# Second router: tokens streamed past the gate weights on 64x32 tiles, and 32x32 blocks turned on VectorE

## The edit

The logits take the gate weights (64 channels by 8 experts, padded with zeros to 32 columns) as weights and stream 96 tokens past them: for each chunk two halves times four pieces, each on its own 32 rows of PSUM. The result has experts on partitions. VectorE turns it in blocks of 32x32 into `gT` (128x576), `gate` reads 8 of each 32 columns from there, writes the gates into `gw_wide` (zeroed once by GpSimd), and VectorE turns that back into `gT`. TensorE's `turn_all` and the waits on it are gone, and the two PSUM banks of turned gates with them. The gates leave for HBM in eight transfers a group, where there were three.

```diff
-GTILES = NT // GROUPS
-GN = 2 * GTILES
+GN = 2 * NT // GROUPS
...
-    "conv": TAPS * CH, "wg": 2 * EXP, "bg": EXP, "order": EXP, "b1": UNITS, "b2": EXP,
+    "conv": TAPS * CH, "wg": 32, "bg": EXP, "order": EXP, "b1": UNITS, "b2": EXP,
...
-GT_LOGITS, GT_APART, GT_ALL = 1, 9, 18
+GT_LOGITS, GT_APART, GT_ALL = 1, 10, 19
 GATE_PIECES = 4
+GATE_PIECE = BANK // GATE_PIECES
+GATES_OUT = 16 * 2 * GATE_PIECES
...
-LOGIT_BANK = [5, 6]
-TURN_BANK = [6, 7]
+LOGIT_BANK = [4, 6]
...
-        spread 4 0, spread 4 1, warm 2 1, spread 4 2, mix 1, logits 0 0, logits 0 1, mix 1, logits 0 2, mix 7, turn_all 0, spread 3 3, spread 3 4,
+        spread 4 0, spread 4 1, warm 2 1, spread 4 2, mix 1, logits 0 0, logits 0 1, mix 1, logits 0 2, mix 7, spread 3 3, spread 3 4,
         spread 3 5, mix 1, conv 2, mix 2, conv 3, mix 4, center 4 3, center 4 4, mix 2, center 4 5, mix 4, root 4 1, mix 6, spread 4 3, spread 4 4,
-        mix 4, spread 4 5, mix 2, logits 1 0, logits 1 1, logits 1 2, mix 8, turn_all 1, mix 118,
+        mix 4, spread 4 5, mix 2, logits 1 0, logits 1 1, logits 1 2, mix 126,
...
-        gw_flat = yraw[:, 3 * GN * EXP:5 * GN * EXP]
-        gT = yraw[0:96, 5 * GN * EXP:5 * GN * EXP + GCOLS // 3].rearrange("p (q n) -> p q n", q=3)
+        gw_wide = sb("gw_wide", [128, 2 * GCH * GATE_PIECE])
+        gT = sb("gT", [128, 2 * GCH * GATE_PIECE])
...
-                sp.wait_ge(gT_done, 3 * (g + 1))
-                dst = gates_hbm[:, GCOLS * g:GCOLS * (g + 1)].rearrange("e (q k n) -> k e q n", q=3, k=3)
-                for k in range(3):
-                    sp.dma_start(dst[k], gT[32 * k:32 * k + 2 * EXP]).then_inc(gates_out[g], 16)
-                sp.wait_ge(gates_out[g], 48)
+                sp.wait_ge(gT_done, g + 1)
+                for half in range(2):
+                    dst = gates_hbm[EXP * half:EXP * half + EXP, GCOLS * g:GCOLS * (g + 1)].rearrange("e (c k n) -> k e c n", k=GATE_PIECES, n=GATE_PIECE)
+                    for k in range(GATE_PIECES):
+                        src = gT[32 * k:32 * k + EXP, GCH * GATE_PIECE * half:GCH * GATE_PIECE * (half + 1)].rearrange("e (c n) -> e c n", n=GATE_PIECE)
+                        sp.dma_start(dst[k], src).then_inc(gates_out[g], 16)
+                sp.wait_ge(gates_out[g], GATES_OUT)
...
-                if i == 3 and c >= GCH:
-                    pe.wait_ge(gT_done, 3)
...
-                for t in tiles(GCH * g + k):
-                    n = 2 * (t - GTILES * g)
-                    mm = pe.matmul(PS[:, LOGIT_BANK[g], EXP * n:EXP * (n + 2)], N[:, t * TILE:(t + 1) * TILE], L("wg"), start=True, stop=True)
+                for half in range(2):
+                    at = slice(64 * half, 64 * half + 64)
+                    for n in range(GATE_PIECES):
+                        a = (GCH * g + k) * BANK + n * GATE_PIECE
+                        mm = pe.matmul(PS[32 * n:32 * n + 32, LOGIT_BANK[g] + half, k * GATE_PIECE:(k + 1) * GATE_PIECE], L("wg")[at],
+                                       N[at, a:a + GATE_PIECE], start=True, stop=True, skip_group_check=True)
                 if k == GCH - 1:
                     mm.then_inc(lg_mm, 1)
-
-            def turn_all(g):
-
-                pe.wait_ge(gt, GT_ALL * (g + 1))
-                if g == 0:
-                    pe.wait_ge(LN[3]["copied"], NCH)
-                else:
-                    pe.wait_ge(LN[4]["normed"], NCH)
-                for t in range(GTILES):
-                    mm = pe.matmul(PS[32 * (t % 3):32 * (t % 3) + 32, TURN_BANK[g], t // 3 * TILE:(t // 3 + 1) * TILE],
-                                   gw_flat[:, 2 * EXP * t:2 * EXP * (t + 2)], E("ident"), start=True, stop=True, skip_group_check=True)
-                mm.then_inc(gT_mm, 3)
...
-                        pe.wait_ge(gT_done, 3 * GROUPS)
-                        pe.wait_ge(LN[4]["normed"], NCH)
+                        pe.wait_ge(gt, GT_ALL + GT_LOGITS)
...
+            pool.memset(gw_wide[:, :], 0.0).then_inc(wide_zero, 1)
+            pool.wait_ge(wide_zero, 1)
...
-                        ve.wait_ge(gT_mm, 3)
-                    raw = PS[:, LOGIT_BANK[g], 0:GN * EXP].rearrange("p (n e) -> p n e", e=EXP)
+                        ve.wait_ge(gates_out[0], GATES_OUT)
+                    n = GCH * GATE_PIECE
+                    then(ve.transpose(gT[:, :].rearrange("p (h n) -> p h n", h=2), PS[:, LOGIT_BANK[g]:LOGIT_BANK[g] + 2, 0:n]), gt)
+                    assert step[gt.name] == GT_ALL * g + GT_LOGITS
+                    raw = gT[:, :].rearrange("p (n e) -> p n e", e=32)[:, :, 0:EXP]
...
-                    then(ve.tensor_tensor(gw[:, :, :], gw[:, :, :], key[:, :, :], ALU.add), gt)
+                    ve.wait_ge(wide_zero, 1)
+                    then(ve.tensor_tensor(gw_wide[:, :].rearrange("p (n e) -> p n e", e=32)[:, :, 0:EXP], gw[:, :, :], key[:, :, :], ALU.add), gt)
...
-                if g:
-                    ve.wait_ge(gates_out[0], 48)
-                ve.wait_ge(gT_mm, 3 * (g + 1))
-                ve.tensor_copy(gT[:, :, :], PS[0:96, TURN_BANK[g], 0:3 * TILE].rearrange("p (q n) -> p q n", q=3)).then_inc(gT_done, 3)
+                ve.transpose(gT[:, :], gw_wide[:, :]).then_inc(gT_done, 1)
+                ve.wait_ge(gT_done, g + 1)
...
-    wg = np.zeros((2, 64, 2, EXP), np.float32)
-    wg[0, :, 0] = wg[1, :, 1] = v["L1_ffn_Wg"]
+    wg = np.zeros((2, 64, 32), np.float32)
+    wg[:, :, 0:EXP] = v["L1_ffn_Wg"]
...
```

More of the change, by code:

```diff
@@ L21 @@
 NCH = COLS // BANK
-CT = BANK // TILE
 GROUPS = 2
@@ L79, in chunk @@
     return slice(c * BANK, (c + 1) * BANK)
-def tiles(c):
-    return range(CT * c, CT * (c + 1))
 def chunks_for(p):
@@ L371, in build @@
         lg_mm, gt, gt_act = sem("lg_mm"), sem("gt"), sem("gt_act")
-        gT_mm, gT_done = sem("gT_mm"), sem("gT_done")
+        wide_zero, gT_done = sem("wide_zero"), sem("gT_done")
         gates_out = [sem(f"gates_out{g}") for g in range(GROUPS)]
@@ L814, in _ @@
                     "route_picks": route_picks, "weights": weights, "bias": bias, "unread": unread, "warm": warm, "hidden0": hidden0,
-                    "down0": down0, "conv": conv, "logits": logits, "turn_all": turn_all, "hidden": hidden,
+                    "down0": down0, "conv": conv, "logits": logits, "hidden": hidden,
                     "down": down}
```

## The computation

```python
x = x + _L0_conv_ref(_ln_c(x), ...)
t = _to_tokens(x)
t = t + _L0_ffn_ref(_ln_t(t), ...)
x = _from_tokens(t, x)
x = x + _L1_conv_ref(_ln_c(x), L1_conv_w)          # 3x3, 64 to 64 channels
t = _to_tokens(x)
t = t + _L1_ffn_ref(_ln_t(t), L1_ffn_Wg, ...)      # changed: its router

def _L1_ffn_ref(x, Wg, bg, W1, b1, W2, b2):        # x (8, 576, 64), 8 experts, 256 hidden
    xf = x.reshape(-1, D)
    gate_logits = xf @ Wg + bg
    top_w, top_i = jax.lax.top_k(gate_logits, 2)
    top_w = jax.nn.softmax(top_w, axis=-1)
    w_dense = jnp.sum(jax.nn.one_hot(top_i, E, dtype=xf.dtype) * top_w[..., None], axis=1)
    for e in range(E):
        h = jax.nn.gelu(xf @ W1[e] + b1[e], approximate=False)
        out = out + w_dense[:, e:e + 1] * (h @ W2[e] + b2[e])
```

## Baseline

| what | value |
|---|---|
| time, median of 3 runs | 288.06 us (287.61 to 288.07) |
| span of the profiled execution | 284.1 us |
| PE busy | 269.6 us (95%) |
| DVE busy | 157.7 us (56%) |
| ACT busy | 144.0 us (51%) |
| chain that ended last | PE 82%, DVE 9%, issue 3%, ACT 3% |
| granted TensorE clock | 1.000 |

### One profiled run, no edit

The page is one execution under the profiler, slowest core; times in us unless marked ns, Lnnn a source line. Parts: engine busy times, 40 slices in busy tenths (PEclk is TensorE's granted clock), DMA queues, the critical chain, the costliest instruction groups (busy, mean ns, idle before and its releaser), DMA issues.

```text
span 284.1 us, 6438 instructions
## 1 busy us (share of the span) xinstructions
PE 269.6 (95%) x2456; PEld 138.9 (49%) x2456; DVE 157.7 (56%) x363; ACT 144.0 (51%) x231; POOL 34.0 (12%) x75
## 2 busy tenths in 40 slices
PE   8899899999899898999989999999999999999993
PEld 6464333345664456657356434533444444444672
DVE  5576987886753375546735148473344444443444
ACT  3643343535368565056612445265555656666671
POOL 6224546300026100000000000000000000000000
PEclk9999999999999999999999999999999999999999
DMA  7726868670000000000029980000876900800010
GB/s 192 287 50 179 224 201 231 198 268 0 0 2 1 2 1 2 2 0 2 0 41 203 208 156 0 2 0 14 178 157 134 201 0 3 163 24 0 2 40 21
DMA packets 11566, 24.09 MB, mean 85 GB/s; under 512 B 2192, under 2 KB 4400, under 8 KB 11408
## 3 DMA queue, kind: packets, MB, share of 16 engines
q1 hardware_dynamic: 9808, 19.19, 27.5%
q0 software_dynamic: 1328, 3.84, 5.4%
q10 hardware_dynamic: 400, 0.66, 0.8%
HBM read 14.73 MB, written 1.33 MB: 57 GB/s over the span
## 4 chain that ended last, share of the span: by engine, by line
PE 82%; DVE 9%; issue 3%; ACT 3%; DVEq 1%; ACTq 0%
PE PS L785 22%; PE PS L808 22%; PE PS L740 6%; PE PS L615 5%; PE PS L511 5%; PE PS L567 3%; PE PS L545 3%; PE PS L713 2%; PE PS L695 2%; PE PS L519 2%; PE PS L604 2%; DVE h L1141 2%; PE PS L754 2%; PE PS L580 1%; DVE roots L1052 1%
## 5 line engine op out<-in xcount | busy, mean ns | idle before, releaser
L785 PE MATMUL PS<-N,late 64*64 64x512 f32 (+1 forms) x640 | 70.6, 550 | 0.0
L951 ACT ACTIVATE amp<-PS,late 128x1024 f32<-128x1024 f32 (+1 forms) x40 | 39.1, 1025 | 34.4 <-PE PS L785 34.4
L951 ACT ACTIVATE h<-PS,late 128x1024 f32<-128x1024 f32 (+1 forms) x40 | 39.1, 1025 | 29.4 <-PE PS L785 29.4
L785 PEld LDWEIGHTS PS<-N,late 64*64 64x64 f32 x640 | 26.1, 132 | 33.1 <-issue 32.1
L808 PE MATMUL PS<-amp,late 64*64 64x512 f32 (+1 forms) x320 | 35.3, 548 | 0.0
L808 PE MATMUL PS<-h,late 64*64 64x512 f32 (+1 forms) x320 | 35.0, 548 | 0.0
L1316 DVE SCALAR_TENSOR_TENSOR D<-PS,late,moved 128x512 f32<-128x512 f32 (+1 forms) x24 | 14.8, 657 | 28.5 <-PE PS L808 22.9
L1316 DVE SCALAR_TENSOR_TENSOR D<-PS,late,gB_odd 128x512 f32<-128x512 f32 x16 | 11.3, 747 | 28.9 <-PE PS L808 28.9
L1322 DVE TENSOR_TENSOR X<-D,X 128x512 f32<-128x512 f32 (+1 forms) x40 | 25.3, 633 | 2.1
L411 POOL DMA_DIRECT2D moved<-amp x40 | 19.7, 497 | 22.3 <-DMA moved<-amp 12.9
L849 ACT ACTIVATE Q<-PS 128x384 f32<-128x384 f32 x24 | 11.6, 489 | 20.9 <-PE PS L511 20.8
(11 more groups left out here) (154 smaller groups left out, 295.0 us busy)
## 6 DMA issues: line engine op xcount, KB each, us to landing
gB_odd<-gates_hbm SPq DMA_DIRECT2D x4, 1024.0 KB, 13.8
moved<-amp SPq DMA_DIRECT2D x40, 96.0 KB, 3.3
moved<-amp POOLq DMA_DIRECT2D x35, 96.0 KB, 3.0
moved<-gates_hbm SPq DMA_DIRECT2D x4, 512.0 KB, 7.4
moved<-gates_hbm SPq DMA_DIRECT2D x2, 1024.0 KB, 9.8
late<-late_in SPq DMA_DIRECT2D x1, 1852.0 KB, 7.6
moved<-gates_hbm SPq DMA_DIRECT2D x4, 256.0 KB, 5.6
mix<-mix_in SPq DMA_DIRECT2D x1, 897.0 KB, 8.9
```

The costliest lines, as they stand in the source:

```text
L785: mm = pe.matmul(PS[64 * r:64 * r + 64, 2 * ring(n) + half, 0:w], L("w1")[rows, u:u + 64], N[rows, a:a + w], start=True, stop=True, skip_g ...
L951: act.activation(h2[n // 2 % 2][:, 2 * (n % 2):2 * (n % 2) + 2, 0:w], pair(ring(n), w), ACT.Gelu, bias=L("b1")[:, BLOCKS * g + b:BLOCKS * ...
```

## Timing with the edit

Faster: a run takes 1.3% less time than it did.

| | before | changed | ratio, 95% interval |
|---|---|---|---|
| first timing | 288.03 us | 283.96 us (282.76 to 285.54) | 0.9869, 0.983 to 0.9908 |
| timed again, on another chip | 287.46 us (286.10 to 290.69) | 284.00 us (283.64 to 286.87) | 0.9913, 0.9877 to 0.9948 |

The change is faster, by about one per cent. The two intervals allow 2.6 to 4.9 us and 1.5 to 3.5 us. Times of one kernel scatter by 2.8 us and more, so the size of the gain is better read from the stages of the traces; they place 2.8 us.

The account below looks back on a forecast made before the run. The prediction took TensorE as the limit from 133 us on. Gains of 1.9 us in the first group and 0.8 us in the second sum to 2.7 us, giving 285.4 us, range 284.2 to 287.8 us.

Parts of the forecast that it names:

- TensorE sets the pace from 133 us on, and gains there stay: From 133 us on, TensorE is the limit to the end, so the gains of 1.9 + 0.8 us stay.
- The logits save 0.8 us a group: On TensorE, 48 short records a group replace 18 long ones, take about 1.4 us and save about 0.8 us.
- A turn on VectorE costs 0.83 us, by the rate of a copy from PSUM: Two 128x576 turns a group on VectorE, about 0.83 us each, scaled from 0.56 us for a 384-column copy.
- The first group ends 1.9 us earlier, limited by VectorE's gating, with the spread's matmuls already done by then: First group: gating starts 0.8 us earlier, ends about 1.2 us earlier; spread already done gives 0.7 us: 1.9 us.
- In the second group TensorE saves 1.6 us and gives 0.8 back at the bank that VectorE clears: Second group: logits and turn save 0.8 us each; TensorE's down-projection waits for VectorE's bank clearing; 0.8 us stays.
- Eight transfers instead of three make the first multiply with gates late, for a few tenths at most: Gate rows leave in eight transfers, some 1.9 us more issue; the first multiply with gates could cost a few tenths.
- The strongest way to slower, a turn at a third of the copy's rate: VectorE's fp32 turns take 2.5 us, three in series with TensorE, 1.7 us longer each: about 290 us; slower 0.09.

## Afterwards

### Why the prediction was right, and which of its terms were off

The main cause of the gain is that the gates no longer go to TensorE and back. With VectorE turning the gates and the logits left as they were, the kernel took 284.52 us, 0.9921 of the kernel before (0.9897 to 0.9946), and its trace is shorter by 1.63 us in the first group and 0.68 us in the second, 2.3 us together. With the new logits alone it took 287.50 us, 0.9987 (0.9948 to 1.0025): no gain that can be told. Both together are 2.8 us shorter in the traces, where 2.7 us was predicted. The time was predicted at 285.4 us, with 284.2 to 287.8 us as the range, and measured at 283.96 and, again, 284.00 us, 0.2 us below that range; what that comes from is told behind the steps.

- **TensorE sets the pace from 133 us on, and gains there stay.** Right: between the two groups both traces take 34.78 us, and after the second group the distances to the end agree within 0.1 us (90.83 us before, 90.92 us after).
- **The logits save 0.8 us a group.** Mis-sized. That came from 16 records of a similar shape in 0.54 us, scaled by their number to 1.4 us. The 48 records took 0.83 us where the old ones took 2.18, 1.35 us less. The time of a burst does not grow in step with its records: 16 of the new ones took 0.40 us and 32 took 0.56. What the two halves of rows add to that by overlapping was not measured apart. The Trainium skill (TensorEngine Tiling (Array Packing), Key Properties) says that different tiles can load weights and multiply in parallel. The trace agrees: the 48 records of 24 products of 64x32 on eight tiles, 243 ns each, and as many weight loads of 106 ns lie within 0.83 us.
- **A turn on VectorE costs 0.83 us, by the rate of a copy from PSUM.** Right: 0.78 us, from PSUM and from SBUF alike, 1.35 ns a column where the copy took 1.44. The Trainium skill (Vector Engine (DVE) Microarchitecture Reference, The reshape front-end and per-opcode configuration) has the transpose "pipelined to sustain one element per cycle per lane"; that a turn costs no more per column than a copy agrees with it.
- **The first group ends 1.9 us earlier, limited by VectorE's gating, with the spread's matmuls already done by then.** The size was near (2.14 us), but partly by luck, and the limit was not the one named. The last turn on VectorE ended 1.73 us earlier than the copy had, not 1.2, since the gating could begin 1.33 us earlier and not 0.8; but the spread's matmuls were not done by then, VectorE waited 0.29 us for TensorE, and instead of 0.7 us that step gave 0.41. The step that failed left ScalarE out: ScalarE takes its part of the gating in its fixed order, the first turn makes that part come later after the logits, and ScalarE stood 1.58 us while a finished product waited for its gelu; TensorE then stood 0.48 us. With the gates' turn alone ScalarE stood 0.70 us there and no gelu held TensorE; with the new logits alone it stood 1.58 us again, and TensorE 0.48. With that part one gelu later the stage was 0.26 us shorter (12.48 us, where it was 12.74), and VectorE was the limit. So of the logits' saving, some 1.35 us, only 0.51 us reached the end of this stage (2.14 less the 1.63 of the turn alone).
- **In the second group TensorE saves 1.6 us and gives 0.8 back at the bank that VectorE clears.** Right in mechanism: 0.72 us stayed. TensorE saved more (1.35 + 0.8 us) and lost more there. The bank set the end, and its clearing began 9.42 us after the start of the logits, where it had been 9.46, so the mis-sized logits did not show. With the clearing put ahead of the last part of the gating the stage took 9.85 us where it had taken 10.97. VectorE's gating is also why the logits alone bring nothing here: with TensorE's turn kept, TensorE reached it earlier and waited 1.58 us there for the gating, and the stage took 11.99 us where it was 11.69.
- **Eight transfers instead of three make the first multiply with gates late, for a few tenths at most.** Right that it comes late (it waited 2.59 us for its load in one trace), and it cost nothing: it ended 0.54 us before TensorE needed its bank. The eight issues took 2.72 us where three had taken 1.27, 1.45 us more and not 1.9.
- **The strongest way to slower, a turn at a third of the copy's rate,** did not come about: 0.78 us and not 2.5.

The medians are more than 2.8 us apart, 4.1 us in the first timing and 3.5 us in the second, and both medians of the changed kernel lie below the predicted range. Most of this is how the executions fall, for those of one kernel gather at two lengths. Of the kernel before, 11 of 23 took 286.1 to 286.8 us and the others 287.5 us and more; of the changed kernel, 5 of 9 took 283.6 to 284.0 us and the others 285.3 us and more. The shorter ones have their medians at 286.56 and 283.74 us, 2.8 us apart as in the traces; the longer ones are 2.2 us apart. The first timing set four executions of 287.6 to 288.1 us against four of which three took 284.0 us or less. The predicted 285.4 us was counted from 288.06 us, a longer one, and met a median of shorter ones; times 288.06 us, the measured ratios would give 284.3 and 285.6 us, inside the range.

What makes an execution long or short stays open. The opening, where TensorE waits for the first loads, differs: the same product began at 5.17 and 6.43 us in two traces of the changed kernel and at 6.73 us with the gates' turn alone. In the trace of the new logits alone a lower clock cost some 1.7 us. The granted clock alone does not part them, since of the twelve longer executions of the kernel before six have a mean of 0.994 and five of 1.000. That these two things make the lengths is not shown.

### What to carry to other kernels

Price a hand-over between two engines by the way there and back, with the copy and with what stands behind it in the lists, and not by the busy time that it takes from the engine that limits. An operation moved to an idle engine lengthens the chain on it: look for every other step that the longer chain now holds up because an engine takes it in a fixed order (here the gelu behind ScalarE's gate step, and VectorE's clearing of a bank behind its gating), and put the work that is ready first. The second of these, done alone, brought 1.1 us in the traces; the first, on top of it, 0.4 us.

### What the runs showed of the hardware

- VectorE's 32x32 turn of 128x576 fp32 took 780 ns from two PSUM banks and 774 ns from SBUF.
- 24 fp32 products of 64 rows by 32 columns with 96 columns streamed, their two halves in two banks, took 0.83 us in one burst; 9 products with 128x128 weights and 16 columns took 2.18 us.
- The granted clock fell to 0.50, its lower level of 1.2 GHz, for about 3.4 us in the trace of the new logits alone (an estimate from its windows: 0.98 in the one before, 0.50, then 0.67), after stretches in which TensorE was busy for 1.39 and 1.35 of 2 us. The kernel before was busy for 1.31 and 1.42 of 2 us at that place in its trace, and its clock did not fall.
